# Attention in a two-layer tower: one mask matmul per head and pass, value product in a score bank, shift rows in four transfers

**Profiler page.** The page is one execution under the profiler, slowest core; times in us unless marked ns, Lnnn a source line. Parts: engine busy times, 40 slices in busy tenths (PEclk is TensorE's granted clock), DMA queues, the critical chain, the costliest instruction groups (busy, mean ns, idle before and its releaser), DMA issues.

```text
span 1800.5 us, 30954 instructions
## 1 busy us (share of the span) xinstructions
PE 1340.7 (74%) x10829; PEld 1106.1 (61%) x10829; DVE 967.5 (54%) x2008; ACT 492.4 (27%) x912; POOL 770.8 (43%) x857
## 2 busy tenths in 40 slices
PE   0011129888885499999999999869899853889980
PEld 0011119666654288889988988759444542778970
DVE  7999475445533743333333334673677446554562
ACT  0000015333330232222222222232455312333430
POOL 4888754112232273656556303460023311554534
PEclk9965559799998699999999999967799986899995
DMA  4000020000001142333233201110011111344523
GB/s 155 6 12 12 13 65 2 2 16 27 28 27 51 38 160 85 118 95 122 87 109 101 70 16 50 51 30 1 3 29 40 34 40 53 112 129 131 158 68 111
DMA packets 67508, 110.56 MB, mean 61 GB/s; under 512 B 15216, under 2 KB 49132, under 8 KB 67116
## 3 DMA queue, kind: packets, MB, share of 16 engines
q0 software_dynamic: 21248, 62.74, 11.6%
q1 hardware_dynamic: 46124, 45.95, 8.7%
HBM read 79.48 MB, written 26.81 MB: 59 GB/s over the span
## 4 chain that ended last, share of the span: by engine, by line
PE 63%; DVE 17%; issue 6%; SPq 4%; POOL 3%; DMA 3%; ACT 3%; DVEq 1%; ACTq 0%; POOLq 0%
PE psS L1550 21%; PE psY L1578 13%; DVE s_t L468 4%; PE psT L1564 4%; SPq L880 3%; PE psS L939 3%; PE psT L958 3%; PE psT L987 3%; PE psS L1012 2%; PE psS L905 2%; POOL rows_in L1646 2%; DVE rows_a L720 2%; ACT a_e L1101 1%; DVE s_v L471 1%; PE psY L919 1%
## 5 line engine op out<-in xcount | busy, mean ns | idle before, releaser
L1550 PE MATMUL psS<-w_hi,e_x 128*128 x800 | 269.0, 401 | 10.8 <-issue 10.8
L1578 PE MATMUL psY<-w_hi,e_hl 128*128 (+1 forms) x1368 | 270.0, 287 | 2.7 <-issue 1.6
L1578 PEld LDWEIGHTS psY<-w_hi,e_hl 128*128 128x128 f32 x1368 | 221.8, 192 | 5.4 <-issue 3.3
L1218 DVE TENSOR_REDUCE a_nm<-psS 128x2 f32<-128x482 f32 (+1 forms) x256 | 155.1, 670 | 78.5 <-PE psS L939 78.5
L1578 PE MATMUL psY<-w_lo,e_hl 128*128 (+1 forms) x684 | 193.9, 283 | 0.0
L1550 PEld LDWEIGHTS psS<-w_hi,e_x 128*128 128x128 f32 x800 | 151.4, 189 | 40.6 <-issue 11.5
L1726 DVE TENSOR_TENSOR e_h<-e_act,psS 128x512 f32<-128x512 f32 x114 | 78.4, 688 | 180.5 <-PE psS L1550 172.8
L606 PE MATMUL psS<-s_v,s_pb 128*32 128x128 f32 x512 | 29.1, 420 | 192.7 <-issue 102.8
L1550 PE MATMUL psS<-w_lo,e_x 128*128 x400 | 157.3, 393 | 0.0
L1676 POOL TENSOR_TENSOR w_lo<-w_stage,w_hi 128x1024 fp32r<-128x1024 f32 x64 | 153.3, 2396 | 5.4
L606 PEld LDWEIGHTS psS<-s_v,s_pb 128*32 128x32 f32 x512 | 25.2, 172 | 196.1 <-issue 105.4
(11 more groups left out here) (274 smaller groups left out, 2848.9 us busy)
## 6 DMA issues: line engine op xcount, KB each, us to landing
w_stage<-in_ffn POOLq DMA_DIRECT2D x64, 512.0 KB, 4.1
e_rows<-rows_in SPq DMA_DIRECT2D x80, 128.0 KB, 3.1
rows_out<-e_y SPq DMA_DIRECT2D x80, 128.0 KB, 2.2
a_q<-a_mt SPq DMA_DIRECT2D x512, 0.5 KB
a_R<-inv_dram POOLq DMA_DIRECT2D x64, 128.0 KB, 2.8
w_stage<-in_ffn SPq DMA_DIRECT2D x16, 512.0 KB, 4.3
rows_in<-s_zero SPq DMA_DIRECT2D x1, 5120.0 KB, 19.8
X<-s_k SPq DMA_DIRECT2D x32, 64.0 KB
```

The lines of the kernel that those rows point to most:

```text
L1218: e.tensor_reduce(self.a_nm[:, s, r:8:4], SA[r].rearrange("p (i k) -> p i k", k=256)[:, :, 0:NK], AX, ALU.max, negate=True).then_inc(S["ma ...
L1550: m = e.matmul(psS[:, bank, :], x(z, dt), w_of(a, PW * j + (PW // DT) * dt + 512 * c, 512), start=k == 0, stop=k == 2 * DT + 1)
L1578: m = e.matmul(psY[:, 0, 0:D], self.e_hl[:, z, at], w_of(a, O2 + D * (4 * c + f), D), start=c == 0 and f == 0 and k == 0, stop=c == HALVES ...
```

**Starting point.**

| | before |
|---|---|
| median of 3 runs | 1811.36 us (1797.62 to 1813.02) |
| profiled execution | 1802.38 us, span 1800.5 us |
| mean granted TensorE clock | 0.882 |
| busy: PE, DVE, ACT, POOL | 74%, 54%, 27%, 43% of the span |
| chain that ended last: PE, DVE, issue, SPq | 63%, 17%, 6%, 4% |

**Reference program.**

```python
# first attention, x is the layernormed (8, 257, 256)
q, k, v = split(x @ w_attn.T);  q, k = rope(q), rope(k)
i, j = arange(257)[:, None], arange(257)[None, :]
window = (i >= 16) & (j >= max(16, i - 32)) & (j <= i + 32)
keep = ~((j < 16) | (i < 16) | window)
scores = where(keep, q @ k.T / 4, -inf)
m = max(scores, -1);  m = where(isfinite(m), m, 0)
e = exp(scores - m)
y = (e / maximum(sum(e, -1), 1e-20)) @ v
h = h + y @ w_proj.T
# ... mixture of experts, then the second attention (bias, no mask, no rope), then experts again
```

**Change tried.** In the first attention the two mask matmuls of a bank become one, whose output is two pieces 336 columns apart, and the masks are widened to 162 and 176 columns a piece. Each bank's mask matmul waits for its own reader alone. The value product goes into SA[0] rather than SB[0], and ScalarE copies it out, between the first and second exponentials of a group; bank 0 is masked last. In both attentions the negated maxima are laid out so that a 128 by 64 transpose puts both query tiles of a quarter on the same partitions, and SyncE issues four transfers a group rather than eight. The preparation no longer clears `a_q`, and clears and multiplies only the sum columns of `a_v_all`.

```diff
+FAR, NEAR = 162, 176
+MASKS = 2 * (FAR + NEAR)
...
-            own.did(e.memset(self.a_v_all[:], 1.0))
-            own.did(e.memset(self.a_q[:], 0.0))
+            sums = self.a_v_all[:, :, :, 0:272].rearrange("p b t (h x) -> p (b t) h x", x=17)[:, :, :, HD]
+            own.did(e.memset(sums, 1.0))
+            own.did(e.memset(self.a_v_all[:, :, :, 272:288], 0.0))
...
-                own.did(e.tensor_scalar(self.a_v_all[:, :, 1], self.a_v_all[:, :, 1], self.const("dup"), None, ALU.mult))
+                masked = self.a_v_all[:, :, 1, 0:272].rearrange("p b (h x) -> p b h x", x=17)[:, :, :, HD]
+                own.did(e.tensor_scalar(masked, masked, self.const("dup"), None, ALU.mult))
...
# SyncE
-                for i in range(QT):
-                    for quarter in range(4):
-                        at = b * 256 + 128 * i + 32 * quarter
-                        p = 32 * quarter + 4 * i
-                        e.dma_start(a_q[row:P:32, te, at:at + 32], self.a_mt[p:p + 4, n % 4]).then_inc(injected[n % 4], 16)
+                here = a_q[row:P:32, te, b * 256:b * 256 + 256].rearrange("r (i k x) -> r i k x", i=QT, x=32)
+                for k in range(4):
+                    e.dma_start(here[:, :, k], self.a_mt[32 * k:32 * k + 4, n % 4]).then_inc(injected[n % 4], 16)
...
# TensorE, scores
+            def far_ends(bank, width):
+                return bass.AP(bank.tensor, bank.offset, [list(bank.ap[0]), [336, 2], [1, width]])
...
-                if n:
+                if full and n:
                     e.wait_ge(S["max"], 4 * n)
                 if not full:
-                    for r in range(GRP):
-                        e.matmul(SA[r][:, 0:146], self.a_ident[:], self.a_mask[:, 0:146], start=True, stop=False, skip_group_check=True)
-                        e.matmul(SA[r][:, 256 + 80:256 + 242], self.a_ident[:], self.a_mask[:, 146:308], start=False, stop=False,
-                                 skip_group_check=True)
+                    for r in (1, 2, 3, 0):
+                        if n:
+                            e.wait_ge(S["max"], 4 * (n - 1) + r + 1)
+                        if n > LAST and r == 0:
+                            e.wait_ge(S["y"], n - LAST)
+                        e.matmul(far_ends(SA[r], FAR), self.a_ident[:], self.a_mask[:, 0:2 * FAR], start=True, stop=False, skip_group_check=True)
...
# TensorE, turned scores
-                if n:
+                if full and n:
                     e.wait_ge(S["exp"], 4 * n)
                     e.wait_ge(S["y"], n - 1)
                 if not full:
                     for r in range(GRP):
-                        e.matmul(SB[r][:, 0:176], ...)
-                        e.matmul(SB[r][:, 256 + 96:512], ...)
+                        if n:
+                            e.wait_ge(S["exp"], 4 * (n - 1) + r + 1)
+                        e.matmul(far_ends(SB[r], NEAR), self.a_ident[:], self.a_mask[:, 2 * FAR:MASKS], start=True, stop=False,
...
# TensorE, values
-                last = 4 * min(n + 1, GROUPS) + (1 if n + 1 < GROUPS else 0)
-                e.wait_ge(S["exp"], last)
+                out = SB[0] if full else SA[0]
+                if full:
+                    ... (as before)
+                else:
+                    e.wait_ge(S["exp"], 4 * n + 4)
+                    e.wait_ge(S["max"], 4 * min(n + LAST, GROUPS - 1) + 1)
+                    if n + LAST >= GROUPS:
+                        e.wait_ge(S["y"], n)
...
# ScalarE
+            def y_out(n):
+                b, te = divmod(n, 4)
+                e.wait_ge(S["pv"], n + 1)
+                e.activation(self.a_y[:, b, te], SA[0][:, 0:256], ACT.Copy).then_inc(S["y"], 1)
             for n in range(GROUPS):
                 for r in range(GRP):
                     exp(n, r)
-                    if full and r == 0:
-                        exp_cls(n)
+                    if r == 0:
+                        if full:
+                            exp_cls(n)
+                        elif n:
+                            y_out(n - 1)
...
# VectorE
-                    e.tensor_reduce(self.a_nm[:, s, r:8:4], SA[r]..., AX, ALU.max, negate=True)
+                    e.tensor_reduce(self.a_nm[:, s, :, r], SA[r]..., AX, ALU.max, negate=True)
...
-                e.transpose(self.a_mt[:, s], self.a_nm[:, s]).then_inc(S["lifted"], 1)
+                e.transpose(self.a_mt[:, s].rearrange("p i x -> p (i x)"), self.a_nm[:, s].rearrange("p i x -> p (i x)")).then_inc(S["lifted"], 1)
...
-                if n >= LAG + 1:
+                if full and n >= LAG + 1:
                     y_out(n - LAG - 1)
```

More of the change, by code:

```diff
@@ L49 @@
 ROPE_MASK = {"cq": (0, 256), "sq": (256, 512), "ck": (512, 768), "sk": (768, 1024),
-             "near_q0": (1024, 1170), "near_q1": (1170, 1332), "near_k0": (1332, 1508), "near_k1": (1508, 1668)}
-MASKS = 644
+             "near_q0": (1024, 1186), "near_q1": (1186, 1348), "near_k0": (1348, 1524), "near_k1": (1524, 1700)}
+FAR, NEAR = 162, 176
+MASKS = 2 * (FAR + NEAR)
 def constant_layout():
@@ L82, in near @@
         return np.where((q >= BAND_REG) & (key >= BAND_REG) & (key < T) & (np.abs(q - key) <= BAND_HALF), -1e30, 0.0)
[L83 to L86, removed]
+    table["near_q0"] = near(p[:, None] + 1, np.arange(FAR)[None, :] + BAND_REG)
+    table["near_q1"] = near(p[:, None] + 1 + P, np.arange(FAR)[None, :] + 80 + BAND_REG)
+    table["near_k0"] = near(np.arange(NEAR)[None, :] + 1, p[:, None] + BAND_REG)
+    table["near_k1"] = near(np.arange(NEAR)[None, :] + 1 + 80, p[:, None] + 1 + P)
     theta = (np.float32(1.0) / np.float32(10000.0) ** (np.arange(0, HD, 2, dtype=np.float32) / np.float32(HD)))
@@ L264, in memory_attention @@
         self.a_wo = sb(s, "a_wo", [P, 4, D])
-        self.a_nm = sb(s, "a_nm", [P, 4, 32])
-        self.a_mt = sb(s, "a_mt", [P, 4, 32])
+        self.a_nm = sb(s, "a_nm", [P, 4, QT, 32])
+        self.a_mt = sb(s, "a_mt", [P, 4, QT, 32])
         self.a_s = sb(s, "a_s", [P, 2, 32])
@@ L808, in attention @@
         GROUPS = 4 * NB
-        LAG = 2
+        LAG, LAST = 2, 3
         S = {n: self.sem(f"at{L}_{n}") for n in (
@@ L875, in sp @@
                 e.wait_ge(S["lifted"], n + 1)
-                for i in range(QT):
-                    for quarter in range(4):
-                        at = b * 256 + 128 * i + 32 * quarter
-                        p = 32 * quarter + 4 * i
-                        e.dma_start(a_q[row:P:32, te, at:at + 32], self.a_mt[p:p + 4, n % 4]).then_inc(injected[n % 4], 16)
+                here = a_q[row:P:32, te, b * 256:b * 256 + 256].rearrange("r (i k x) -> r i k x", i=QT, x=32)
+                for k in range(4):
+                    e.dma_start(here[:, :, k], self.a_mt[32 * k:32 * k + 4, n % 4]).then_inc(injected[n % 4], 16)
             for s in range(4):
-                e.wait_ge(injected[s], 16 * 8 * (GROUPS // 4))
+                e.wait_ge(injected[s], 64 * (GROUPS // 4))
         def pe(e):
@@ L945, in turned_scores @@
                 b, te = divmod(n, 4)
-                e.wait_ge(injected[n % 4], 128 * (n // 4 + 1))
-                if n:
+                e.wait_ge(injected[n % 4], 64 * (n // 4 + 1))
+                if full and n:
                     e.wait_ge(S["exp"], 4 * n)
@@ L951, in turned_scores @@
                     for r in range(GRP):
-                        e.matmul(SB[r][:, 0:176], self.a_ident[:], self.a_mask[:, 308:484], start=True, stop=False, skip_group_check=True)
-                        e.matmul(SB[r][:, 256 + 96:512], self.a_ident[:], self.a_mask[:, 484:644], start=False, stop=False,
+                        if n:
+                            e.wait_ge(S["exp"], 4 * (n - 1) + r + 1)
+                        e.matmul(far_ends(SB[r], NEAR), self.a_ident[:], self.a_mask[:, 2 * FAR:MASKS], start=True, stop=False,
                                  skip_group_check=True)
@@ L975, in values @@
                 b, te = divmod(n, 4)
-                last = 4 * min(n + 1, GROUPS) + (1 if n + 1 < GROUPS else 0)
-                e.wait_ge(S["exp"], last)
-                if n == GROUPS - 1:
-                    e.wait_ge(S["y"], n)
+                out = SB[0] if full else SA[0]
+                if full:
+                    last = 4 * min(n + 1, GROUPS) + (1 if n + 1 < GROUPS else 0)
+                    e.wait_ge(S["exp"], last)
+                    if n == GROUPS - 1:
+                        e.wait_ge(S["y"], n)
[3 more added lines that the diff above has]
+                    if n + LAST >= GROUPS:
+                        e.wait_ge(S["y"], n)
                 if full:
@@ L986, in values @@
                         h = head(te, r)
-                        m = e.matmul(SB[0][ROWS[r], 0:256], v_all[:, b, kt, 17 * h:17 * h + 32], self.a_e[:, n % 2, r, 256 * kt:256 * kt + 256],
+                        m = e.matmul(out[ROWS[r], 0:256], v_all[:, b, kt, 17 * h:17 * h + 32], self.a_e[:, n % 2, r, 256 * kt:256 * kt + 256],
                                      start=kt == 0, stop=kt == 1 and not full)
```

(29 more changed lines are left out.)

**Predicted.** It took TensorE's order to bound the first attention, SyncE's transfer issues to delay the second, and GpSimd's work to slow VectorE in the first layernorm. 37 + 13 + 6 = 56 us off 1811 gave about 1755 us, range 1738 to 1777.

**Outcome.** Faster: a run takes 3.5% less time than it did.

The changed kernel takes 1744.44 us (median of 4 runs, 1743.52 to 1747.13) against 1811.63 us (1797.62 to 1813.02). The ratio is 0.9649, with a 95% interval from 0.9608 to 0.969. So the traces account for 55 us of the 67.

A forecast was written before the change was run, and what follows sets the result against it.

The forecast's parts named there:

- First loop: 1.2 us a pass, 37 us in all: First attention's loop: the period falls from 5.94 to about 4.75 us, 37 us over 31 groups.
- The two terms named: First attention's loop: the 0.59 us wait for ScalarE's exponential goes, and merged masks save 0.55 us a group.
- ScalarE's copy hidden behind three mask matmuls: First attention's loop: ScalarE's new copy takes about 0.4 us, but three mask matmuls run meanwhile.
- Second loop: 13 us foreseen: Second attention: four transfer issues instead of eight halve the 15.4 us that weight loads waited; 13 us counted.
- other waits end close behind: Second attention: the reason given for counting 13 us from halving the issue time; no wait named, no separate size.
- First layernorm: 6 us foreseen: First layernorm: with smaller clears and multiply, GpSimd's preparation and VectorE's slow stretch end about 6 us earlier.
- The strongest way to no gain at all: First loop's copy costs 1.3 us more a group and transfers land later: about 1815 us; no separate chance given.

**Why the prediction held, and which of its terms were off.**

The main cause of the gain is the first attention's loop, where a pass fell from 5.94 to 4.94 us and the loop from 188.9 to 153.6 us: 35 of the 55 us between the traces. Two things made it. First, the value product no longer overwrites a bank that ScalarE's exponential of the next group reads, so TensorE doesn't wait 0.59 us a pass for it. With the product back in that bank, and VectorE copying it out, the pass took 5.47 us and the kernel 1763.9 us instead of 1744.4. Second, one mask matmul a bank instead of two. With two again the pass took 5.22 us and the kernel 1756.1 us. The bank is worth 0.72 us a pass with two masks (5.94 to 5.22) and 0.53 with one (5.47 to 4.94), the masks 0.47 or 0.28; the difference of 0.19 is ScalarE's new copy, which two masks a bank hide and one doesn't.

The prediction was 1755 us, within 1738 to 1777, a gain of 56 us; the measured 1744 us, a gain of 67, lies in the range, and the traces differ by 55 us. That the sum fits the traces so well is partly luck, since its terms missed in both directions:

- *First loop: 1.2 us a pass, 37 us in all.* The mechanism was right, and the steady pass was over-counted. It fell by 1.00 us, 27 us over 27 steady passes. The two terms named, 0.59 us for the wait and 0.55 for the masks, make 1.14 and not 1.2, a period of 4.80 and not 4.75 us, and 35 us over 31 passes. Each alone gave 0.72 and 0.47 us (to 5.22 with two masks, to 5.47 in the old bank), which would make 1.19. The step that failed is the one that had ScalarE's copy hidden behind three mask matmuls: the masks ahead of the scores take 0.98 us with the copy in their way and 0.79 us without, so 0.19 us stay visible in each pass. What brought the loop back to 35 us was a term that the prediction did not have, the first four passes, which fell from 27.6 to 19.5 us. (With the same first loop they took 19.9 us in the kernel without the second attention's multiply and 21.5 us in the one with the old clears, so 6 to 8 us.) The granted clock shows a part of it: 0.62 over the 16 us from 329 us before, 0.89 over the 16 us from 321 us after, that is mostly the 2.4 GHz level instead of mostly the 1.2 GHz level.

The windows of that stretch, before:

```profile
329.00:345.00 16.00, 11.13 (x84) 8.62 (x80) 7.72 (x15) 0.00 (x0) 0.00 (x0) 0.62 0.01 2
```

and after (time window, its length, busy us of PE, PEld, DVE, ACT and POOL, granted clock, DMA share, GB/s):

```profile
321.00:337.00 16.00, 12.44 (x102) 7.71 (x101) 9.02 (x18) 2.96 (x5) 0.00 (x0) 0.89 0.01 2
```

- *End of the first attention: nothing foreseen, 6.2 us measured.* Before, VectorE's last but one inversion of sums stood in program order behind its copy of a late group's values; it was done at 531.98 us though its transfer had been issued at 523.43. With the copies on ScalarE the inversion runs when its sums have landed. With VectorE copying again the stretch was 3.0 us longer, with the product back in the old bank as well 6.6 us. The prediction looked at the loop alone and not at what VectorE's freed place lets start sooner.
- *Second loop: 13 us foreseen, 2.8 us measured.* This is the term that failed outright. It took 15.4 us in which TensorE's weight loads waited for the shift transfers for time that can be won. The matmuls themselves waited 6.1 us for them, since a weight load can wait while a matmul runs. Against free passes, which take 4.24 us in both traces, the 27 steady passes before were only 8.4 us too long in all (122.9 less 114.5), so no more than that was to be had. About 2 us of it lie in 14 passes of 4.35 to 4.44 us: SyncE's eight issues of 0.50 us with 0.04 between them make 4.37 us a pass, 0.13 more than a free one. The other 6.3 us lie in six passes of 4.9 to 5.6 us, in each of which TensorE stood idle until a transfer had landed; what made these six late isn't shown. With eight transfers put back the loop took 147.1 us instead of 142.1, while the waits of the weight loads read 17.2 us.
- *What was left there moved to another wait.* The prediction named no wait that would take the transfers' place beyond "other waits end close behind". After the change 5.1 us are still lost against free passes, in four passes of 5.4 to 5.7 us, in each of which TensorE waits for VectorE's copy of the values. GpSimd's multiply of 2.36 us holds VectorE's tiny minimum ahead of that copy for 1.9 to 2.1 us instead of 0.17. With the multiply left out no such pass remained, and the 27 steady passes took 114.5 us instead of 119.6. The multiply was there before the change too and held the minimum for 1 us or more three times, but TensorE's last wait in the long passes was then for a transfer. The Trainium skill says in "SBUF — State Buffer", section "Who interferes with whom", that a VectorE instruction with two inputs in SBUF contends with a GpSimd instruction that reads SBUF, through an exclusive lock; the trace agrees, 1.96 us against 0.17 for the same instruction.
- *First layernorm: 6 us foreseen, 7.2 measured; the second layernorm's 3.2 us were not counted.* With the old clears and the old multiply put back the starts of the scores moved by 6.8 and 3.3 us, and the kernel took 12.1 us more. The reason given was right: VectorE's steps crawl while GpSimd works (16.84 us for six, 2.03 us after), so GpSimd's work is on the chain even though GpSimd itself is done earlier than VectorE. The slow stretch ended at 257.5 us before and at 251.5 us after, which is the 6 us; the remaining 1.2 us were not traced further.
- *The strongest way to no gain at all* was that ScalarE's copy, which stands between two exponentials, costs 1.3 us a pass, and that the transfers land later. The copy cost 0.19 us a pass, and no wait for transfers appeared.

About 12 of the 67 us between the medians are not in the two traces: the profiled run of the kernel before took 9 us less than its median, and that of the changed kernel 3 us more than its. The cause of these 12 us stays open. Nor was it shown which part of the change keeps the clock up in the first passes.

**What to carry to other kernels.**

Price a wait by periods, not by the idle time that the profile puts down to it: look for iterations of the same loop in which it did not occur, and take the difference. Here 15 us of recorded waits of weight loads were worth at most 8 and brought 3, because another wait, for VectorE's copy behind a held minimum, took 5 of them. When a result and the input of the next step share a bank, moving the result to the bank whose reader is done first can take an engine out of the ring altogether; then look for the new last waiter (here the copy, 0.19 us a pass). An idle engine's clears are not free if another engine is slowed while they run (a VectorE step of 0.41 us took 2.17 us beside GpSimd's clear of the queries and 6.14 us beside its multiply): shrink them to what is read.

**What the runs showed that was not expected.**

- Mask matmuls of 146 to 176 columns cost 0.10 to 0.12 us each, about as much as 256 columns of the projections (1.43 us for twelve); one of 352 costs 0.16. Here width below 256 columns gave back almost nothing; the number of matmuls counted.
- The first mask matmul after scores or values costs 0.26 to 0.28 us, about 0.16 more than the next, in the passes read of both kernels with two masks a bank. Merging doesn't take that away: of the four merged masks ahead of the turned scores the first two take 0.54 us and the next two 0.32.
- Two kernels with the same second loop, the changed one and the one with the product in its old bank, gave 142.1 and 138.2 us for it, by how often GpSimd's multiply held VectorE's minimum and TensorE waited behind it (four long passes against one). A comparison of a few microseconds in that loop needs more than one trace.
- In the first loop, which has no such minimum, the same multiply leaves every steady pass at 4.94 us. VectorE's row maxima read PSUM alone there, and four of them took 2.36 us beside the multiply, as in passes without it:

```profile
455.59 2.36 DVE L1242 TENSOR_REDUCE a_nm<-psS 128x2 f32<-128x482 f32 x4 [2.30 <-PE psS L946]
...
455.80 2.36 POOL L1179 TENSOR_TENSOR a_y<-a_y,a_R 128x1024 f32<-128x1024 f32 x1 [2.53 <-DMA a_R<-inv_dram]
```
